# Two tiles of rows gathered ahead of GpSimd's wait for the inverse counts, and the store of these counts moved from ScalarE's queue to SyncE's

## The chip, the cores and the metric

The kernel runs on one core of a Trainium2 chip. The metric is device time in microseconds (us) of one execution, as a median of several runs. The core has TensorE (PE; its weight loads are PEld), VectorE (DVE), ScalarE (ACT), GpSimd (POOL) and SyncE (SP). SP does nothing but issue DMAs; ACT and POOL issue some too. Work is ordered by semaphores, written out by hand.

## The reference

```python
h = jnp.maximum(_layernorm(x, axis=-1), 0.0)          # x: 1250 x 768
seg = edge_type * n + dst                             # 20000 edges, 34 relations
agg = segment_sum(h[src], seg, num_segments=34 * n)
cnt = segment_sum(ones, seg, num_segments=34 * n)
mean = agg.reshape(34, n, -1) / maximum(cnt, 1.0).reshape(34, n, 1)
h1 = einsum('rni,rio->no', mean, W_rel) + h @ W_root + b_rgcn
xw = h1 @ W_gcn
deg = segment_sum(ones, dst, num_segments=n) + 1.0
dinv = rsqrt(deg); norm = dinv[src] * dinv[dst]
out = segment_sum(xw[src] * norm[:, None], dst, num_segments=n)
out = x + out + xw * (dinv * dinv)[:, None] + b_gcn
```

What matters here is the middle: for each relation the rows h[src] of its edges are summed by destination, divided by the count of the cell (destination, relation), and multiplied by the 768x768 weights of that relation.

## The kernel before

**First part.** The edges are sorted into tiles of 128 rows, each tile of one relation, through one-hot matmuls (`move_group`). Between these TensorE multiplies the ten node blocks of h by W_root (`root_half`); ScalarE copies each product out (`root_out`), and GpSimd adds it to the table `node_sums` in DRAM with an indirect DMA that accumulates (`add_root(b)`, line 448). Blocks 0 to 5 count on one semaphore, blocks 6 to 9 on `s_root2st`. VectorE turns the counts of the cells into inverse counts (`inv`, line 1052, 125 x 340 floats), and these are stored to the DRAM table `inverse_counts` by two DMAs (112 partitions and 13), in 1250 pieces of 34 floats, that is 136 bytes each. ScalarE issues them in line 692, behind `tile_hi(0, 0)`.

**The tile loop.** Some 136 tiles t follow, two to a pass of `pair(j)`, with buffer u = t % 2. For each tile:

- GpSimd gathers 128 rows of h twice with indirect DMAs (`gather_h`, lines 460 and 463: the first edge of a cell into `h_gathered`, the second into `h_gathered_too`), two tiles ahead, as soon as TensorE has merged the tile that used the buffer (`s_T`). It then adds an earlier tile's messages to `node_sums` (`add_messages`, line 473, from t = 2 on) and gathers the 128 inverse counts of tile t (`gather_inverse`, line 468, into `invbuf`).
- VectorE adds the two gathered halves (`rows_together`, line 1023), makes one-hots of destinations (lines 945 to 952, over the first 80 tiles), the matrix of equal destinations (line 1028) and the row numbers of the add (`sum_row`, line 1042), then, where the relation changes, the low part of the next weights (`split_next_lo`, line 771).
- TensorE merges equal destinations while it transposes (`tile_merge`, line 1266) and multiplies (`tile_product`, lines 1162 to 1164); over the first 80 tiles it also takes in VectorE's one-hots (`dst_move`, line 1252).
- ScalarE rounds the transposed tile (`tile_hi`, line 662), VectorE takes the rest (`tile_lo`, line 1058), and ScalarE copies the product out with the inverse count as scale (`tile_out`, line 678, waits for `invbuf`). Where the relation changes ScalarE rounds the weights that SyncE has loaded into `w_raw` (line 549, two halves).

**The order that counts here.** Each engine works in program order. GpSimd's is: add_root(0) to add_root(7); rows of tiles 0 and 1; add_root(8), add_root(9); a wait for the stored inverse counts (`s_invst`), for the spare rows (`s_spare`) and for the adds of blocks 6 to 9 (`s_root2st`); then the loop, whose first pass gathers rows of tile 2, inverse counts of tile 0, rows of tile 3, inverse counts of tile 1. SyncE's is: inputs, W_root, the bias rows, the first relation's weights, two small stores of zeros, then a loop of weight loads (line 390), each of which waits until both engines have split the weights before it (`s_whi`, `s_wlo`). VectorE's order at the start of the loop is `tile_lo(1)`, `rows_together(2)`, one-hots and `sum_row` of tile 0, the split of the second weights, `tile_lo(2)`, `rows_together(3)`, one-hots of tile 1. ScalarE's is `tile_hi(1)`, the split of the second weights, `tile_out(0)`, `tile_hi(2)`. TensorE's is merge of tile 1, product of tile 0, `dst_move` of tile 0, merge of tile 2, product of tile 1, `dst_move` of tile 1.

**The end.** After the last tile `node_sums` is loaded, multiplied by W_gcn, stored as `xw_rows`, gathered over the edges and summed by destination.

Of the kernel before, what the change touches and what calls it, by code (L numbers as in the profile page):

```python
# [5 lines left out]
def relational_gnn_kernel(  # L6
# [38 lines left out]
    R = W_rel.shape[0]  # L45
    ND, NB = 125, 10
    WIDE = 112
    PARTS = ((0, WIDE), (WIDE, ND))
# [43 lines left out]
    inv_dram = nc.dram_tensor("inverse_counts", (N * R, 1), f32, kind="Internal").ap()  # L92
    xw_dram = nc.dram_tensor("xw_rows", (N, D), f32, kind="Internal").ap()

    def nodes(ap):
        return ap.rearrange("(b d) f -> d b f", b=NB)

    def weights(ap):
        return ap.rearrange("(c p) n -> p c n", c=KC)

    with ExitStack() as ctx:
# [3 lines left out]
        def sem(name):  # L105
            return ctx.enter_context(nc.semaphore(name))
# [42 lines left out]
        def after_root(name, shape, dt, size):  # L149

            here = late_at[0]
            late_at[0] += -(-size // 32) * 32
            assert late_at[0] <= acc_at + 4 * LATE * D
            return nc.alloc_sbuf_tensor_at(name, shape, dt, offset=here)
# [82 lines left out]
        s_inv, s_invst = sem("inverse_ready"), sem("inverse_stored")  # L237
# [9 lines left out]
        s_T, s_hi, s_lo = sem("tile_transposed"), sem("tile_hi"), sem("tile_lo")  # L247
# [76 lines left out]
        inv = after_root("inverse", [ND, NB, R], f32, 4 * NB * R)  # L324
# [48 lines left out]
        @block.sync  # L373
        def _(sp):
            for n, a in enumerate((src, dst, edge_type)):
                sp.dma_start(edges_i[:, n, :], a.rearrange("(p t) -> p t", p=EP)).then_inc(s_edges, 16)
            for c in range(CHUNKS):
                for lo, hi in PARTS:
                    sp.dma_start(xt[lo:hi, 2 * c:2 * c + 2, :],
                                 nodes(x)[lo:hi, 2 * c:2 * c + 2, :]).then_inc(s_x[c], 16)  # L380
            for c in range(CHUNKS):
                sp.wait_ge(s_x[c], 32)
            sp.dma_start(wroot[:, :, :], weights(W_root)).then_inc(s_rootw, 16)
            sp.dma_start(sum_dram[0:N, :], b_rgcn.partition_broadcast(N)).then_inc(s_base, 16)

            def load_relation(r):
                if not isinstance(r, int):
                    sp.wait_ge(s_wlo, 2 * r)
                    sp.wait_ge(s_whi, 2 * r)
                sp.dma_start(wraw[:, :, :],  # L390
                             W_rel[bass.ds(r, 1), :, :].rearrange("o (c p) n -> p (o c) n", c=KC)
                             ).then_inc(s_wload, 16)

            load_relation(0)

            sp.wait_ge(s_zero, 1)
            sp.dma_start(h_dram[N:N + P, :].rearrange("p (k d) -> p k d", d=P),
                         selector[0][:, :].unsqueeze(1).broadcast_to((P, KC, P))).then_inc(s_hz, 16)  # L400
            sp.dma_start(sum_dram[N:N + P, :].rearrange("p (k d) -> p k d", d=P),
                         selector[0][:, :].unsqueeze(1).broadcast_to((P, KC, P))).then_inc(s_spare, 16)
            with sp.Fori(1, R) as r:
                load_relation(r)
            sp.wait_ge(s_wlo, 2 * R)
            sp.wait_ge(s_whi, 2 * R)
            sp.dma_start(wraw[:, :, :], weights(W_gcn)).then_inc(s_wload, 16)

            sp.wait_ge(s_both, tiles_done(sp) + 2)
            sp.sem_inc(s_passed)  # L410
            for lo, hi in PARTS:
                sp.dma_start(bgcn[lo:hi, :], b_gcn.partition_broadcast(hi - lo)).then_inc(s_bias, 16)
            sp.wait_ge(s_root2st, 16 * (NB - LATE))
            for u in range(2):
                sp.wait_ge(s_sc[u], tiles_done(sp) * 8)
                sp.sem_inc(s_passed)
            for g, (b0, b1) in enumerate(LOADS):
                if b0 == NB - LATE:
                    sp.wait_ge(s_dT, NB + 1)
                for lo, hi in PARTS:  # L420
                    sp.dma_start(acc[lo:hi, slot_of(b0):slot_of(b0) + b1 - b0, :],
                                 nodes(sum_dram[0:N, :])[lo:hi, b0:b1, :]).then_inc(s_suml[g], 16)
            for b in range(NB):
                sp.wait_ge(s_xw, b + 1)
                for lo, hi in PARTS:
                    sp.dma_start(xw_dram[b * ND + lo:b * ND + hi, :], acc[lo:hi, slot_of(b), :]).then_inc(s_xwst, 16)
            for b in range(NB):
                sp.wait_ge(s_fin, b + 1)
                for lo, hi in PARTS:
                    sp.dma_start(out[b * ND + lo:b * ND + hi, :], acc[lo:hi, b, :]).then_inc(s_out, 16)  # L430
            sp.wait_ge(s_out, 32 * NB)
# [3 lines left out]
        def _(pool):  # L435
# [10 lines left out]
            def add_root(b):  # L446
                pool.wait_ge(s_dev, b + 1)
                nc.gpsimd.indirect_dma_start(
                    sum_dram, bass.IndirectOffsetOnAxis(node_row[:, b:b + 1], 0), acc[:, b, :], None,
                    compute_op=ALU.add).then_inc(s_rootst if b < LATE else s_root2st, 16)  # L450
# [8 lines left out]
            def gather_h(t, u):  # L459
                nc.gpsimd.indirect_dma_start(  # L460
                    rows[u][:, :], None, h_dram,
                    bass.IndirectOffsetOnAxis(idx_src[:, t:t + 1], 0)).then_inc(s_rows[u], 16)
                nc.gpsimd.indirect_dma_start(  # L463
                    rows2[u][:, :], None, h_dram,
                    bass.IndirectOffsetOnAxis(idx_src2[:, t:t + 1], 0)).then_inc(s_rows2[u], 16)
# [11 lines left out]
            def pair(j):  # L477
                for u in range(2):
                    t = 2 * j + u
                    pool.wait_ge(s_T, t + 1)  # L480
                    gather_h(t + 2, u)
                    if t >= 2:
                        pool.wait_ge(s_evac, t - 1)
                        pool.wait_ge(s_sidx, t - 1)
                        if t >= 3:
                            pool.wait_ge(s_sc[1 - u], 16 * ((t - 1) // 2))
                        add_messages(u)
                    gather_inverse(t, u)
# [3 lines left out]
                gather_h(u, u)  # L492
            add_root(HELD)
            add_root(HELD + 1)
            pool.wait_ge(s_invst, 32)
            pool.wait_ge(s_spare, 16)
            pool.wait_ge(s_root2st, 16 * (NB - LATE))
# [46 lines left out]
        def _(act):  # L544
# [92 lines left out]
            for i in range(GROUPS // 2):  # L637
# [5 lines left out]
                b = EARLY + i // 2  # L643
# [43 lines left out]
                    tile_out(2 * j + u, u, j)  # L687

            tile_hi(0, 0)
            act.wait_ge(s_inv, 1)  # L690
            for lo, hi in PARTS:
                act.dma_start(inv_dram.rearrange("(b d r) o -> d b (r o)", b=NB, r=R)[lo:hi, :, :],
                              inv[lo:hi, :, :]).then_inc(s_invst, 16)
            act.wait_ge(s_deg, 1)
            nc.scalar.activation(deg[:, 1, :], deg[:, 0, :], ACT.Sqrt).then_inc(s_sdeg, 1)
            every_pair(act, pair)
# [674 lines left out]
```

## Time and profile before

| | before |
|---|---|
| median of 3 runs | 1662.83 us (1660.46 to 1665.43) |
| the profiled execution | 1661.28 us, its span 1659.5 us |
| PE busy | 1529.6 us (92%) |
| DVE busy | 1087.6 us (66%) |
| POOL busy | 933.1 us (56%) |
| ACT busy | 527.9 us (32%) |
| chain that ended last, by engine | PE 62%, DMA 17%, DVE 9%, issue 5%, POOL 4% |

The page gives each engine's busy time and the chain of work that ended last, followed back from the end: at each step to what released it. "Issue" is time in which an engine waited for nothing that the profile shows. What the change touches lies at 186 to 240 us of the span, between the first part and the tile loop.

### The profile page before, as it was taken

How to read it: one execution, taken by the hardware profiler on the slowest of the kernel's cores; microseconds unless marked ns; L12 is line 12 of the kernel's file. 1: busy time of each engine (PE TensorE's matmuls, PEld its weight loads, DVE VectorE, ACT ScalarE, POOL GpSimd, SP SyncE). 2: the span in 40 equal slices, each digit the busy share in tenths (PEclk: the TensorE clock that was granted, in tenths of full speed). 3: DMA queues.
4: the chain of work that ended last, by engine and by line, in shares of the span. 5: the costliest groups of instructions: out<-in, count | busy, mean ns of one | idle time of the engine just before them, and what ended most of it. 6: DMA issues, size and time to landing. Idle time of an engine off the chain costs nothing.

```text
span 1659.5 us, 33650 instructions
## 1 busy us (share of the span) xinstructions
PE 1529.6 (92%) x8866; PEld 1349.7 (81%) x8867; DVE 1087.6 (66%) x2338; ACT 527.9 (32%) x635; POOL 933.1 (56%) x738
## 2 busy tenths in 40 slices
PE   0899879999999999999999999999999939799998
PEld 0577669999999999999999989999999939655554
DVE  9899846666666666666665565565565532388887
ACT  7578323433343333333333432333332302000000
POOL 0110346666666566666666676776676550377764
PEclk9999989999999999999999999999999969899999
DMA  8611368888878887888788888888888751489997
GB/s 224 167 40 35 92 195 202 206 219 229 206 202 229 223 204 200 234 217 208 201 237 212 209 210 248 207 205 249 225 207 244 164 121 55 159 304 306 320 310 260
DMA packets 103485, 339.64 MB, mean 205 GB/s; under 512 B 19576, under 2 KB 21487, under 8 KB 103450
## 3 DMA queue, kind: packets, MB, share of 16 engines
q0 software_dynamic: 63136, 229.68, 54.8%
q1 hardware_dynamic: 37495, 105.55, 19.1%
q10 hardware_dynamic: 2819, 4.01, 0.9%
q8 instruction: 13, 0.21, 0.0%
q14 instruction: 22, 0.18, 0.0%
HBM read 269.38 MB, written 73.63 MB: 207 GB/s over the span
## 4 chain that ended last, share of the span: by engine, by line
PE 62%; DMA 17%; DVE 9%; issue 5%; POOL 4%; ACT 1%; DVEq 1%; ACTq 0%; SPq 0%; POOLq 0%
PE psY L1162 13%; PE psY L1164 12%; PE psY L1163 12%; DMA node_sums<-y_out,sum_row 11%; PE psT L1266 8%; PE psY L1329 7%; PE psT L1329 3%; DMA w_raw<-xw_rows,idx_xw 2%; PE psY L1208 2%; PE psT L1252 2%; DVE oh_c L929 1%; POOL invbuf L468 1%; DVE oh_hi L921 1%; DMA h_gathered_too<-h_rows,idx_src 1%; POOL h_gathered L460 1%
## 5 line engine op out<-in xcount | busy, mean ns | idle before, releaser
L1162 PE MATMUL psY<-w_ring,a_hi 128*128 (+1 forms) x1752 | 611.6, 349 | 0.0
L1164 PE MATMUL psY<-w_ring,a_lo 128*128 (+1 forms) x1752 | 589.2, 336 | 0.0
L1163 PE MATMUL psY<-w_ring,a_hi 128*128 (+1 forms) x1752 | 588.7, 336 | 0.0
L473 POOL DMA_INDIRECT node_sums<-y_out,sum_row x136 | 230.0, 1691 | 237.8 <-DVE sum_row L1042 168.4
L1162 PEld LDWEIGHTS psY<-w_ring,a_hi 128*128 128x128 f32 (+1 forms) x1752 | 332.3, 190 | 0.0
L1163 PEld LDWEIGHTS psY<-w_ring,a_hi 128*128 128x128 f32 (+1 forms) x1752 | 330.8, 189 | 0.0
L1164 PEld LDWEIGHTS psY<-w_ring,a_lo 128*128 128x128 f32 (+1 forms) x1752 | 329.5, 188 | 0.0
L678 ACT ACTIVATE y_out<-psY,invbuf 128x768 f32<-128x768 f32 x136 | 122.5, 901 | 625.9 <-PE psY L1164 406.9
L1058 DVE TENSOR_TENSOR a_lo<-psT,a_hi 128x768 fp32r<-128x768 f32 x137 | 130.9, 955 | 215.6 <-ACT a_hi L662 213.8
L520 POOL DMA_INDIRECT w_raw<-xw_rows,idx_xw x162 | 153.2, 946 | 138.7 <-DMA xw_rows<-acc 76.8
L1266 PE MATMUL psT<-same_dst,h_gathered 128*128 128x128 f32 x1644 | 213.8, 280 | 15.3 <-DVE same_dst L1028 8.8
L460 POOL DMA_INDIRECT h_gathered<-h_rows,idx_src x138 | 181.2, 1313 | 80.9 <-PE psT L1266 38.3
L1266 PEld LDWEIGHTS psT<-same_dst,h_gathered 128*128 128x128 f32 x1644 | 198.0, 193 | 25.4 <-DVE same_dst L1028 20.7
L771 DVE TENSOR_TENSOR w_ring<-w_raw,w_ring 128x2304 f32 (+1 forms) x70 | 176.0, 2555 | 47.5 <-ACT w_ring L549 25.2
L463 POOL DMA_INDIRECT h_gathered_too<-h_rows,idx_src x138 | 163.6, 1186 | 42.0 <-issue 39.6
L468 POOL DMA_INDIRECT invbuf<-inverse_counts,idx_cell x136 | 161.2, 1185 | 41.4 <-issue 41.4
L1023 DVE TENSOR_TENSOR h_gathered<-h_gathered,h_gathered_too 128x768 f32<-128x768 f32 x138 | 131.2, 951 | 60.8 <-DMA h_gathered_too<-h_rows,idx_src 60.1
L1329 PE MATMUL psY<-w_raw,selector 128*125 128x384 f32 x432 | 151.6, 493 | 12.2 <-DMA w_raw<-xw_rows,idx_xw 11.4
L549 ACT CAST w_ring<-w_raw 128x2304 f32 (+1 forms) x70 | 145.2, 2123 | 31.6 <-issue 24.8
L1329 PEld LDWEIGHTS psY<-w_raw,selector 128*125 128x125 f32 x432 | 80.9, 190 | 74.5 <-issue 12.5
L662 ACT CAST a_hi<-psT 128x768 fp32r<-128x768 f32 x137 | 109.5, 799 | 95.9 <-PE psT L1266 95.6
L1128 DVE TENSOR_TENSOR x_nodes<-psY,x_nodes 125x768 f32 x108 | 103.4, 957 | 29.1 <-PE psY L1329 21.2
(228 smaller groups left out, 1400.4 us busy)
## 6 DMA issues: line engine op xcount, KB each, us to landing
w_raw<-in_L_gnn_W_rel_dram SPq DMA_DIRECT2D x34, 2304.0 KB
node_sums<-in_L_gnn_b_rgcn_dram SPq DMA_DIRECT2D x1, 3750.0 KB
x_nodes<-in_x_dram SPq DMA_DIRECT2D x5, 672.0 KB
h_rows<-h_gathered ACTq DMA_DIRECT2D x10, 336.0 KB
xw_rows<-acc SPq DMA_DIRECT2D x10, 336.0 KB
out_dram<-acc SPq DMA_DIRECT2D x10, 336.0 KB
acc<-node_sums SPq DMA_DIRECT2D x4, 672.0 KB
w_raw<-xw_rows,idx_xw POOLq DMA_INDIRECT x162, 4.5
```

What stands on the lines that cost most here:

```text
L460: nc.gpsimd.indirect_dma_start(rows[u][:, :], None, h_dram, bass.IndirectOffsetOnAxis(idx_src[:, t:t + 1], 0)).then_inc(s_rows[u], 16)
L463: nc.gpsimd.indirect_dma_start(rows2[u][:, :], None, h_dram, bass.IndirectOffsetOnAxis(idx_src2[:, t:t + 1], 0)).then_inc(s_rows2[u], 16)
L468: nc.gpsimd.indirect_dma_start(invbuf[u][:, :], None, inv_dram, bass.IndirectOffsetOnAxis(idx_cell[:, t:t + 1], 0)).then_inc(s_invg[u], 16)
L473: nc.gpsimd.indirect_dma_start(sum_dram, bass.IndirectOffsetOnAxis(sum_row[u][:, 0:1], 0), ysb[u][:, :], None, compute_op=ALU.add).then_in ...
L520: nc.gpsimd.indirect_dma_start(rows6[:, u, :], None, xw_dram, bass.IndirectOffsetOnAxis(idx_xw[:, w:w + 1], 0)).then_inc(s_g6[u], 16)
L549: nc.scalar.copy(dest(cs), wraw[:, cs, :]).then_inc(s_whi, 1)
L771: V.tensor_tensor(dest(1, cs), wraw[:, cs, :], dest(0, cs).bitcast(f32), ALU.subtract).then_inc(s_wlo, 1)
L1162: mm(o, hi, w_hi(c, h), start=(c == 0), stop=False)
L1163: mm(o, hi, w_lo(c, h), start=False, stop=False)
L1164: last = mm(o, lo, w_hi(c, h), start=False, stop=(c == KC - 1))
L1266: last = mm(tview(0, P)[:, c, :], rows[u][:, c * P:(c + 1) * P], same[u][:, :], start=True, stop=True)
L1329: last = mm(agg_psum(u % 3)[:, h, :], selector[u % 3][:, 0:ND], rows6[:, u, :][:, h * HALF:(h + 1) * HALF], start=True, stop=True)
```

## The change

1. GpSimd gathers the rows of tiles 2 and 3 behind add_root(9) and ahead of the three waits. Each pair of gathers waits for its tile's buffer (`s_T` 1, then 2) as before. In `pair(0)` these two calls drop out; nothing else of the loop changes.
2. The two DMAs that store the inverse counts go from ScalarE's program (behind `tile_hi(0, 0)`) to SyncE's, in front of the loop that begins with the second weight load. SyncE waits there until VectorE has made them (`s_inv`).

```diff
@@ SyncE
             sp.dma_start(sum_dram[N:N + P, :].rearrange("p (k d) -> p k d", d=P),
                          selector[0][:, :].unsqueeze(1).broadcast_to((P, KC, P))).then_inc(s_spare, 16)
+            sp.wait_ge(s_inv, 1)
+            for lo, hi in PARTS:
+                sp.dma_start(inv_dram.rearrange("(b d r) o -> d b (r o)", b=NB, r=R)[lo:hi, :, :],
+                              inv[lo:hi, :, :]).then_inc(s_invst, 16)
             with sp.Fori(1, R) as r:
                 load_relation(r)
@@ GpSimd
                 for u in range(2):
                     t = 2 * j + u
-                    pool.wait_ge(s_T, t + 1)
-                    gather_h(t + 2, u)
                     if t >= 2:
+                        pool.wait_ge(s_T, t + 1)
+                        gather_h(t + 2, u)
                         pool.wait_ge(s_evac, t - 1)
...
             add_root(HELD)
             add_root(HELD + 1)
+            for u in range(2):
+                pool.wait_ge(s_T, u + 1)
+                gather_h(u + 2, u)
             pool.wait_ge(s_invst, 32)
@@ ScalarE
             tile_hi(0, 0)
-            act.wait_ge(s_inv, 1)
-            for lo, hi in PARTS:
-                act.dma_start(inv_dram.rearrange("(b d r) o -> d b (r o)", b=NB, r=R)[lo:hi, :, :],
-                              inv[lo:hi, :, :]).then_inc(s_invst, 16)
             act.wait_ge(s_deg, 1)
```

GpSimd's order before, from the last adds of root blocks to tile 1 of the loop. `first_root_blocks_stored`, `other_root_blocks_stored` and `inverse_stored` are `s_rootst`, `s_root2st` and `s_invst`; `tile_transposed` is `s_T`.

```order
L448 DMA node_sums<-acc,node_row 1378x768 [waits dense_evacuated] x2
L460 DMA h_gathered<-h_rows,idx_src 128x768 [waits other_root_blocks_stored,tile_transposed,spare_rows_stored,inverse_stored]
L463 DMA h_gathered_too_65<-h_rows,idx_src_64 128x768
L468 DMA invbuf<-inverse_counts,idx_cell 128x1
L460 DMA h_gathered<-h_rows,idx_src 128x768 [waits tile_transposed]
L463 DMA h_gathered_too_66<-h_rows,idx_src_64 128x768
L468 DMA invbuf<-inverse_counts,idx_cell 128x1
```

GpSimd's order now, the same stretch (the code's lines stand four further down):

```order
L452 DMA node_sums<-acc,node_row 1378x768 [waits dense_evacuated] x2
L464 DMA h_gathered<-h_rows,idx_src 128x768 [waits tile_transposed]
L467 DMA h_gathered_too_65<-h_rows,idx_src_64 128x768
L464 DMA h_gathered<-h_rows,idx_src 128x768 [waits tile_transposed]
L467 DMA h_gathered_too_66<-h_rows,idx_src_64 128x768
L472 DMA invbuf<-inverse_counts,idx_cell 128x1 [waits other_root_blocks_stored,spare_rows_stored,inverse_stored]
L472 DMA invbuf<-inverse_counts,idx_cell 128x1
```

The four row gathers stand ahead of the waits for the stores, and the two gathers of inverse counts follow these waits back to back.

SyncE's order before, from the first weight load into the loop (line 390 is the load, 399 and 401 the stores of zeros):

```order
L390 DMA w_raw<-in_L_gnn_W_rel_dram 128x6x768
L399 DMA h_rows<-selector 768x1x128 [waits zero_rows_made]
L401 DMA node_sums<-selector 768x1x128
L403 UNCONDITIONAL_BRANCH
L403 ISA
L390 ISA [waits w_hi_ready,w_lo_ready]
L390 DMA w_raw<-in_L_gnn_W_rel_dram 128x6x768
```

SyncE's order now:

```order
L390 DMA w_raw<-in_L_gnn_W_rel_dram 128x6x768
L399 DMA h_rows<-selector 768x1x128 [waits zero_rows_made]
L401 DMA node_sums<-selector 768x1x128
L405 DMA inverse_counts<-inverse 112x10x34 [waits inverse_ready]
L405 DMA inverse_counts<-inverse 13x10x34
L407 UNCONDITIONAL_BRANCH
L407 ISA
L390 ISA [waits w_hi_ready,w_lo_ready]
L390 DMA w_raw<-in_L_gnn_W_rel_dram 128x6x768
```

The store now stands in SyncE's queue between the zeros and the second weight load, behind a wait for VectorE.

## Rows read from the trace of the kernel before

**Rows 1.** Chain that ended last, by time: start us, us, what, 203 to 240

```profile
205.86 14.01 DMA inverse_counts<-inverse
...
221.49 4.77 DMA h_gathered_too<-h_rows,idx_src
...
239.05 0.46 PE psT L1252 x4
```

**Rows 2.** Timeline, GpSimd: start us, us, line, operation, [idle before <-releaser]

```profile
191.85 0.98 POOL L463 DMA_INDIRECT h_gathered_too<-h_rows,idx_src  x1 [0.30 <-issue]
...
205.13 2.00 POOL L448 DMA_INDIRECT node_sums<-acc,node_row  x1 [5.70 <-ACT acc L616]
220.18 1.00 POOL L460 DMA_INDIRECT h_gathered<-h_rows,idx_src  x1 [13.05 <-DMA inverse_counts<-inverse]
...
222.77 0.94 POOL L468 DMA_INDIRECT invbuf<-inverse_counts,idx_cell  x1 [0.30 <-issue]
```

**Rows 3.** One line's instructions: line 448 over the whole run, its ten adds

```profile
DMA to landing us min/median/max: 10.3/11.5/14.2
```

**Rows 4.** The same for line 448 at 185 to 189 us alone: add_root(7)

```profile
L448 POOL DMA_INDIRECT node_sums<-acc,node_row x1: 1984/1984/1984, 185.8 to 185.8; - x1
...
DMA to landing us min/median/max: 11.0/11.0/11.0
```

**Rows 5.** The same for line 448 at 204 to 206 us: add_root(9)

```profile
DMA to landing us min/median/max: 14.2/14.2/14.2
```

**Rows 6.** The same for `h_rows` at 191 to 193 us: tile 0's second gather

```profile
DMA to landing us min/median/max: 6.8/6.8/6.8
```

**Rows 7.** Timeline, VectorE

```profile
195.66 2.27 DVE L1052 RECIPROCAL inverse<-inverse 125x340 f32<-125x340 f32 x1
...
202.72 1.82 DVE L1023 TENSOR_TENSOR h_gathered<-h_gathered,h_gathered_too 128x768 f32<-128x768 f32 x2
...
231.35 5.03 DVE L771 TENSOR_TENSOR w_ring<-w_raw,w_ring 128x2304 f32 x2 [1.65 <-issue]
...
236.29 0.95 DVE L1058 TENSOR_TENSOR a_lo<-psT,a_hi 128x768 fp32r<-128x768 f32 x1
```

**Rows 8.** Timeline, TensorE

```profile
228.25 0.74 PE L1252 MATMUL psT<-oh_hi,oh_v 125*128 125x168 f16 x4 [11.32 <-DVE oh_v L952]
...
237.77 0.34 PE L1164 MATMUL psY<-w_ring,a_lo 128*128 x1
```

**Rows 9.** Timeline, ScalarE and its queue

```profile
205.51 1.94 ACTq L692 DMA_DIRECT2D inverse_counts<-inverse  x2
...
214.79 4.13 ACT L549 CAST w_ring<-w_raw 128x2304 f32 x2 [4.09 <-DMA w_raw<-in_L_gnn_W_rel_dram]
226.51 0.90 ACT L678 ACTIVATE y_out<-psY,invbuf 128x768 f32<-128x768 f32 x1 [7.59 <-DMA invbuf<-inverse_counts,idx_cell]
231.72 0.81 ACT L662 CAST a_hi<-psT 128x768 fp32r<-128x768 f32 x1 [4.31 <-PE psT L1266]
```

**Rows 10.** Timeline, SyncE's queue

```profile
22.32 13.19 SPq L390 DMA_DIRECT2D w_raw<-in_L_gnn_W_rel_dram  x1
```

**Rows 11.** The same, 195 to 250 us (two weight loads and the wait between them)

```profile
202.97 33.94 SPq L390 DMA_DIRECT2D w_raw<-in_L_gnn_W_rel_dram  x2
```

**Rows 12.** Stretches: us, busy us (count) PE PEld DVE ACT POOL, PEclk, DMA share, GB/s

```profile
204.00:210.00 6.00, 4.02 (x26) 3.86 (x26) 1.49 (x2) 1.92 (x4) 2.00 (x1) 0.82 0.99 321
210.00:216.00 6.00, 6.00 (x33) 5.84 (x32) 0.96 (x1) 1.91 (x2) 0.00 (x0) 0.90 0.70 176
216.00:222.00 6.00, 0.93 (x6) 0.61 (x4) 0.00 (x0) 2.92 (x2) 1.51 (x2) 0.96 0.19 31
222.00:228.00 6.00, 0.00 (x0) 0.00 (x0) 1.65 (x5) 0.90 (x1) 4.78 (x5) 0.50 0.75 213
```

**Rows 13.** The same for a stretch among the first 80 tiles and one behind them

```profile
400.00:450.00 50.00, 49.55 (x322) 47.12 (x322) 33.00 (x81) 14.36 (x14) 32.43 (x25) 1.00 0.85 235
...
950.00:1000.00 50.00, 47.50 (x298) 45.63 (x297) 27.73 (x48) 14.95 (x15) 35.91 (x26) 1.00 0.83 220
```

## The prediction

> **What bounds the kernel now.** I read the chain that ended last first. Over the tile loop it is TensorE's matmuls, and in the stretch of the change it leaves TensorE: through the store of the inverse counts, from 205.86 for 14.01 us, so to 219.87; then the row gathers of tile 2, landed at 221.49 + 4.77 = 226.26; then VectorE's work on them; and back to TensorE at 239.05 [rows 1]. The timelines of the engines say what that costs. GpSimd has issued its last add of a root block at 207.13 and sits idle for 13.05 us behind the store [rows 2]. TensorE is idle for 11.32 us until 228.25, so from the end of tile 0's product at 216.93, for one-hots that VectorE makes behind the rows of tile 2 [rows 8]. From 239.05 on it is close to full (49.55 of 50 us) up to about tile 80, and a little less behind that (47.50 of 50), where the chain runs in turns over the scatter adds [rows 13]. Every wait in the loop is for another step of the loop, none for a fixed point of time, so what TensorE gains at 239.05 I carry to the end unchanged.
>
> **What GpSimd really waits for.** The chain names the store, but the waits are three. The add of root block 9, issued at 205.13, takes 14.2 us to land, that is until 219.33 [rows 2, 5], 0.54 us ahead of the store. So moving the store alone would be worth about half a microsecond: the add would hold GpSimd instead. The move of the gathers is what takes the rows off both.
>
> **The gathers.** Nothing is added in number: four row gathers and two inverse gathers stand in another order. Now GpSimd ends add_root(9) at 207.13; the merge of tile 0 is done by 206, so the pair for tile 2 is issued from 207.4 and its second gather at about 208.7 (0.30 between issues and about 1 us each, [rows 2]); the pair for tile 3 waits for the merge of tile 1 (about 209.9) and is out by 212.3. They then lie in GpSimd's DMA queue behind the add. What such a place costs is shown once: add_root(7), issued at 185.80, landed 11.0 us later, at 196.8 [rows 4], and tile 0's second gather, issued at 191.85, took 6.8 us and landed at 198.65 [rows 2, 6], 1.9 us behind that add, while the same gather in an empty queue took 4.77 [rows 1]. I read this as: rows behind an add land 1.9 us after it. When does add_root(9) land? The ten adds took 10.3 to 14.2 us with a median of 11.5 [rows 3]. The 14.2 is this very one, and it is the only one that had the inverse store beside it; that store is now gone by then, but the four gathers (4 x 384 KB) are there instead. I take the median, 216.6, so rows of tile 2 at 218.5. Bounds: 205.13 + 10.3 + 1.9 = 217.3 and 205.13 + 14.2 + 1.9 = 221.2; and, if the queue did not hold them at all, 208.7 + 4.8 = 213.5. Bandwidth as a cross-check: from 204 to 222 the DMA engines were busy for 6 x (0.99 + 0.70 + 0.19) = 11.3 us, and 1.57 MB more at 321 GB/s take 4.9 us, which ends at 220.2 for all four gathers [rows 12]; tile 2's are the first half. It agrees.
>
> **What follows the rows.** VectorE's sequence behind the landing is fixed: 226.26 landed, 239.05 TensorE goes on, 12.8 us, with both halves of the weight split (231.35 for 5.03 us) inside [rows 1, 7]. Rows at 218.5 instead of 226.26 move it by 7.7 us: the split begins at 223.6 and TensorE goes on at 231.3. **This is the gain, 7.7 us**, if three other arrivals stay ahead:
> - TensorE itself. From the one-hots to the end of the next product it needed 228.25 to 238.1, 9.9 us, part of that at the lower of its two clock levels: the granted share was 0.50 over 222 to 228, after it had stood idle [rows 8, 12]. The idle time shrinks from 11.3 to about 3.6 us, so the clock can only do as well or better. From 220.5 that ends at 230.4, 0.9 us ahead of 231.3. Hidden, and if it were to stay low for 3 us longer than before, it would cost about 0.6.
> - The inverse counts. GpSimd passes its waits at 216.6 (the add, if the store is earlier) and issues at 216.9; the same gather went from 222.77 to ScalarE's start at 226.51, 3.7 us [rows 2, 9]. So tile_out(0) at about 221, after the last gathers before it in the queue. tile_hi(2) follows at 223 or 224, and VectorE wants it at 228.6 (before: 236.29, [rows 7]). Slack over 4 us. With the add at 219.33 it is 2 us less, still hidden.
> - The second weights. Their rounding started at 214.79 for 4.13 us [rows 9]; VectorE now wants the first half at 223.6. Slack over 6 us.
>
> **The store.** The inverse counts are ready at 197.93 [rows 7], so SyncE passes its new wait there. What is queued behind it is the second weight load, issued at 202.97 before [rows 11], once VectorE's split of the first weights was done, before 202.72 [rows 7]. The two issues of the store took 1.94 us on ScalarE's queue [rows 9]: SyncE is through at about 200, and the load is issued as before. I cost the wait at nothing, and its cover is those 2.9 us. The store's pieces fall into 200 to 204. The gathers of tiles 0 and 1 land at 198.65 and some 2 us later, and VectorE takes them from 202.72 [rows 6, 7], so they have 2 us or more to spare. On ScalarE 1.94 us of issue go, ahead of tile_hi(1), which waited for TensorE anyway: nothing. Can the load suffer from standing behind the store in one queue? From below, nothing: the store is over by 204. From above, the store needs its whole 14.0 us (198 to 212) and the load moves none of its bytes until then: 212 + (214.79 - 202.97) = 223.8. Then ScalarE's rounding (4.13) ends at 227.9, tile_out(0) (0.90) at 228.8, tile_hi(2) (0.81) at 229.6 [rows 9], VectorE starts tile_lo(2) 1.0 us late, and the gain is 6.7. I take nothing, since add and loads, not the 0.17 MB of the store, filled the queues in the rows of its 14 us [rows 12].
>
> The Trainium skill (DMA: Bandwidth & Descriptors, Queues, rings and completion order) states that a DMA engine takes descriptors of one queue in order and goes round-robin between queues; by that rule the load cannot overtake the store any more, as it could from two queues, and the sum would give the 6.7 of the upper bound at worst. No row here shows a load behind small pieces on one queue.
>
> **The sum.** Against the profiled execution: 1661.28 - 7.7 = 1653.6. That execution stands 1.55 below the median of the three runs, so for a median: 1662.83 - 7.7 = **1655.1 us**. With the bounds of the add, 1653.9 and 1657.8. Something like 0.3%, 5 us, is what a measurement of this kernel can tell from no change; its own three runs lie 5 us apart.
>
> **Rivals.**
> - Rows not held by the queue. For it: gather and add have different targets, and the rule for tile 0 is read from one case. Against: the one case is clear. Rows at 213.5 make TensorE the next bound (216.93 + 9.9 = 226.8), or the inverse counts, if the add still lands at 219.33: 219.6 + 3.7, then 0.90 and 0.81 on ScalarE [rows 9], then 2.8 on VectorE (as from 236.29 to 239.05, [rows 1, 7]) give 227.8. Gains 12.2 and 11.2: 1650.6 and 1651.6. Chance 0.13.
> - A smaller gain, under 5 us. The add lands later still, held by the weight load and four gathers (DMA share 0.99 over 204 to 210, [rows 12]), or the weights do. Each us of the add beyond 14.2 costs one: with 2 more the gain is 3.0, 1659.8. Chance 0.14.
> - The gain is lost later, or the stall is only renamed. For it: behind tile 80 the chain runs over scatter adds, and TensorE has 2.5 us of idle in 50 [rows 13]. Against: adds count tiles, too, not time. 1662.8, chance 0.08.
> - Slower, by one mechanism: SyncE's queue. One weight load's issue there held SyncE for 13.19 us, behind earlier transfers [rows 10]. If the store takes 14.0 us and the load's issue is then held as long again, the load starts at 225.2 and lands at 237.0; rounding in two halves to 241.1, VectorE's second half (2.5, half of 5.03) 241.1 to 243.6 against 236.38 before [rows 7]: 7.2 us later, 1670.0. It decides from a landing of the weights at about 230; up to 222.8 it costs nothing. Against it: the 0.17 MB. Chance 0.05.
>
> **How the numbers follow.** The forecast (rows behind the add, gain 5 to 9) has 0.60, the rivals 0.13, 0.14, 0.08 and 0.05. Faster by over 0.3%: 0.60 + 0.13, less a little for the spread of the medians, 0.72. Within 0.3%: 0.14 + 0.08 and that little, 0.23. Slower: 0.05. The range leaves out the slower case, the lost gain and a little of the smaller one (0.17 in all): 1650.3 to 1660.5.
>
> **What would show it.** In the new trace: the pair of tile 2 issued at 207 to 209, landing at 217 to 221, right behind the add (held by the queue) or near 213 (not held); TensorE's gap behind the product of tile 0 down from 11.3 to 3 to 5 us; GpSimd's wait ended by the add of root blocks and not by the store; the store landed before 212; ScalarE's rounding of the second weights still near 215; VectorE's split begun near 223.6; TensorE going on near 231.3, and from there the same pace per tile up to the end. A rounding start beyond 222.8, or a landing of the rows beyond 224, would make the prediction wrong.

## The result, and the profile after

| | before | changed |
|---|---|---|
| median of 15 runs | 1662.26 us | 1654.65 us |
| lowest to highest | 1656.45 to 1666.14 | 1651.61 to 1659.30 |
| ratio, 95% interval | | 0.9962 (0.9950 to 0.9974) |
| the profiled execution, its span | 1661.28, 1659.5 | 1658.94, 1657.1 |
| PE busy | 1529.6 (92%) | 1525.9 (92%) |

By the ratio the change takes 0.38%, 6.3 us. The two medians lie 7.6 us apart; the forecast was 7.7 us.

The chain of the changed kernel, in order of time, answers to [rows 1]:

```profile
207.76 11.64 DMA h_gathered_too<-h_rows,idx_src
219.50 0.96 DVE h_gathered L1026
...
226.97 2.55 DVE w_ring L774
...
232.19 0.46 PE psT L1255 x4
```

The store of the inverse counts has left the chain. The row gather of tile 2 now stands on it with 11.64 us from issue to landing, against 4.77 before. GpSimd's timeline (to set beside [rows 2]) shows why that is no loss, since it is issued 13.7 us earlier:

```profile
204.15 2.00 POOL L452 DMA_INDIRECT node_sums<-acc,node_row  x1 [5.70 <-ACT acc L623]
206.46 1.00 POOL L464 DMA_INDIRECT h_gathered<-h_rows,idx_src  x1 [0.30 <-issue]
207.76 0.98 POOL L467 DMA_INDIRECT h_gathered_too<-h_rows,idx_src  x1 [0.30 <-issue]
...
218.32 0.94 POOL L472 DMA_INDIRECT invbuf<-inverse_counts,idx_cell  x1 [7.07 <-DMA node_sums<-acc,node_row]
```

The last row answers the question of the three waits: what ends GpSimd's wait is now the add of root block 9, not the store. The instructions of line 452 (add_root) at 204 to 206 us, beside [rows 5]:

```profile
L452 POOL DMA_INDIRECT node_sums<-acc,node_row x1: 2001/2001/2001, 204.2 to 204.2; - x1
...
DMA to landing us min/median/max: 13.4/13.4/13.4
```

So the add lands at 217.55 and the rows of tile 2 at 219.40, 1.9 us behind it. TensorE's timeline (beside [rows 8]), then SyncE's queue and ScalarE's rounding of the second weights (beside [rows 9 to 11]):

```profile
206.41 1.57 PE L1269 MATMUL psT<-same_dst,h_gathered 128*128 128x128 f32 x12 [1.98 <-issue]
...
221.40 0.74 PE L1255 MATMUL psT<-oh_hi,oh_v 125*128 125x168 f16 x4 [7.03 <-DVE oh_v L955]
...
232.19 0.46 PE L1255 MATMUL psT<-oh_hi,oh_v 125*128 125x168 f16 x4 [0.42 <-DVE oh_v L955]
```

```profile
196.99 1.12 SPq L405 DMA_DIRECT2D inverse_counts<-inverse  x2
202.01 28.06 SPq L390 DMA_DIRECT2D w_raw<-in_L_gnn_W_rel_dram  x2
```

```profile
203.03 0.81 ACT L623 ACTIVATE acc<-psY 125x768 f32<-125x768 f32 x1 [6.93 <-PE psY L1211]
...
215.39 4.12 ACT L556 CAST w_ring<-w_raw 128x2304 f32 x2 [6.57 <-DMA w_raw<-in_L_gnn_W_rel_dram]
...
256.97 0.90 ACT L685 ACTIVATE y_out<-psY,invbuf 128x768 f32<-128x768 f32 x1 [0.30 <-PE psY L1167]
```

**A ruler for what follows.** ScalarE's copy of root block 9 starts at 203.03 here and at 204.01 before: the parts ahead, which the change doesn't touch, differ by 1 us from one execution to the next. So I measure the stretch from there to ScalarE's copy-out of tile 4, here 256.97 - 203.03 = 53.9 us. The same two instructions of the kernel before, in ScalarE's timeline:

```profile
204.01 0.81 ACT L616 ACTIVATE acc<-psY 125x768 f32<-125x768 f32 x1 [6.93 <-PE psY L1208]
...
263.83 0.90 ACT L678 ACTIVATE y_out<-psY,invbuf 128x768 f32<-128x768 f32 x1 [0.56 <-PE psY L1164]
```

That is 59.8 us: the change takes 5.9 us off the stretch. The two profiled spans differ by 2.4 us only, but the medians by 7.6. The profiled execution of the change, at 1658.94 us, is the second longest of its 15, 4.3 us above their median; that of the kernel before is 1.0 us below its own. In this pair the changed kernel is 6.2 us ahead at the copy-out of tile 76 (849.92 against 856.10) and gives 3.8 us back behind it, where TensorE isn't full in either (48.52 of 50 us before and 49.03 after over 1000 to 1050). One profile of each is no measure of some microseconds there.

### The profile page after: what moved, and what is told of

Its sections match the earlier page's. It is cut to its first block, busy times and chain, and to the rows that moved or that the text cites. A ratio compares the mean times of both kernels' runs of the same rounds, so it can differ in the third digit from the quotient of the medians.

```text
span 1657.1 us, 33649 instructions
## 1 busy us (share of the span) xinstructions
PE 1525.9 (92%) x8866; PEld 1345.4 (81%) x8867; DVE 1086.8 (66%) x2338; ACT 527.8 (32%) x635; POOL 928.7 (56%) x738
## 4 chain that ended last, share of the span: by engine, by line
PE 57%; DMA 18%; DVE 11%; issue 6%; POOL 4%; DVEq 1%; ACT 1%; ACTq 0%; SPq 0%; POOLq 0%
DMA node_sums<-y_out,sum_row 12%; PE psY L1165 12%; PE psY L1167 12%; PE psY L1166 12%; PE psT L1269 7%; PE psY L1332 6%; DMA w_raw<-xw_rows,idx_xw 3%; PE psT L1332 3%; DVE oh_c L932 2%; PE psY L1211 2%; DVE oh_hi L924 2%; PE psT L1255 2%; POOL invbuf L472 2%; DMA h_gathered_too<-h_rows,idx_src 1%; DVE oh_v L927 1%
## 5 line engine op out<-in xcount | busy, mean ns | idle before, releaser
L1332 PE MATMUL psY<-w_raw,selector 128*125 128x384 f32 x432 | 152.4, 495 | 12.7 <-DMA w_raw<-xw_rows,idx_xw 11.8
L1332 PEld LDWEIGHTS psY<-w_raw,selector 128*125 128x125 f32 x432 | 81.0, 190 | 75.7 <-issue 13.7
```

What stands on the lines that cost most here:

```text
L1332: last = mm(agg_psum(u % 3)[:, h, :], selector[u % 3][:, 0:ND], rows6[:, u, :][:, h * HALF:(h + 1) * HALF], start=True, stop=True)
```

## The experiments

Eight kernels. "Mark" is ScalarE's copy of root block 9, "stretch" the ruler above. Each ratio is to the kernel before on the same chip; the kernel before has a median of 1662.60 us beside experiments 1 to 4 and 1661.65 beside 5 to 8, so kernels are compared by their ratios and stretches.

| kernel | stretch, us | median, us | ratio (95%) |
|---|---|---|---|
| before | 59.8 | | 1 |
| the change | 53.9 | 1654.65 | 0.9962 (0.9950 to 0.9974) |
| 1 gathers only | 54.8 | 1654.84 | 0.9951 (0.9934 to 0.9967) |
| 2 store only | 59.2 | 1661.55 | 0.9994 (0.9982 to 1.0006) |
| 3 tile 2 ahead of the add | 51.5 | 1651.71 | 0.9934 (0.9918 to 0.9951) |
| 4 and counts early | 48.6 | 1650.60 | 0.9922 (0.9907 to 0.9937) |
| 5 wait for the adds later | 53.9 | 1656.13 | 0.9972 (0.9961 to 0.9983) |
| 6 store four times | 61.8 | 1662.12 | 1.0008 (0.9993 to 1.0022) |
| 7 store eight times | 73.4 | 1677.90 | 1.0101 (1.0080 to 1.0121) |
| 8 tile 2, then counts | 49.2 | 1650.75 | 0.9946 (0.9929 to 0.9964) |

### 1 and 2: which half of the change gives the gain

Experiment 1 takes the store back to ScalarE's queue:

```diff
@@ SyncE
-            sp.wait_ge(s_inv, 1)
-            for lo, hi in PARTS:
-                sp.dma_start(inv_dram..., inv[lo:hi, :, :]).then_inc(s_invst, 16)
@@ ScalarE
             tile_hi(0, 0)
+            act.wait_ge(s_inv, 1)
+            for lo, hi in PARTS:
+                act.dma_start(inv_dram..., inv[lo:hi, :, :]).then_inc(s_invst, 16)
```

> The kernel of the change with the store of the inverse counts back on ScalarE's queue (only the row gathers are moved). The mark used in all of these runs is the stretch from ScalarE's copy of root block 9 to its copy-out of tile 4: 59.8 us before, 53.9 us with the whole change. Theory (the row gathers give the gain, and their landing stands behind the add of root block 9 in GpSimd's queue): rows of tile 2 land about 1.9 us behind that add, which takes 13.4 to 14.2 us, so 0 to 1 us later than with the whole change; stretch 54 to 55 us, time 5 to 6 us under the kernel before. Rival (the store's place gives it): the gain is gone or under 2 us, stretch 58 to 60 us. Side question: with the store in a queue of its own again, ScalarE's rounding of the second weights starts about where it did before (10.8 us behind the copy of root block 9; 12.4 with the whole change) if the shared queue cost the load anything, and at 12.4 still if the four gathers did.

Stretch 54.8 us, ratio 0.9951 (8.1 us, where I had expected 5 to 6): the gathers alone give the gain. The stretch is 0.8 us longer than with the change because the add takes 14.1 us instead of 13.4. GpSimd now waits for the store, and ScalarE's copy-out of tile 0 is 3.5 us later against the mark than with the change (22.0 against 18.5 us), without a price to match:

```profile
223.96 0.94 POOL L468 DMA_INDIRECT invbuf<-inverse_counts,idx_cell  x1 [11.44 <-DMA inverse_counts<-inverse]
```

Rounding of the second weights starts 10.9 us behind the mark (12.4 with the change), which by the expectation speaks for a cost of the shared queue. Experiment 2 doesn't bear that out. It is the kernel before with the store on SyncE alone:

```diff
@@ SyncE
+            sp.wait_ge(s_inv, 1)
+            for lo, hi in PARTS:
+                sp.dma_start(inv_dram..., inv[lo:hi, :, :]).then_inc(s_invst, 16)
             with sp.Fori(1, R) as r:
@@ ScalarE
-            act.wait_ge(s_inv, 1)
-            for lo, hi in PARTS:
-                act.dma_start(inv_dram..., inv[lo:hi, :, :]).then_inc(s_invst, 16)
```

> The kernel before with the store moved to SyncE alone. Theory (the add of root block 9 holds GpSimd at almost the same time as the store): GpSimd's wait ends with the add of the root block instead of the store, 13 to 14.2 us behind the add's issue; stretch 58.5 to 59.8 us, time within 1.5 us of the kernel before. Rival (the store was the bound, as the chain names it): stretch 54 us, 5 us or more faster.

0.9994, stretch 59.2. GpSimd's wait is renamed, as the prediction had it:

```profile
219.33 1.00 POOL L464 DMA_INDIRECT h_gathered<-h_rows,idx_src  x1 [12.52 <-DMA node_sums<-acc,node_row]
```

Here the store shares SyncE's queue and rounding starts 10.5 us behind the mark, sooner than in any other run. So the 1.5 us by which the change delays the weights show neither with the shared queue alone nor with the gathers alone, only where both are there. What makes them up I can't say; they cost nothing, since 18.7 us would still have been in time (experiment 6).

### 3: do the rows stand behind the add

```diff
             add_root(HELD)
-            add_root(HELD + 1)
-            for u in range(2):
-                pool.wait_ge(s_T, u + 1)
-                gather_h(u + 2, u)
+            pool.wait_ge(s_T, 1)
+            gather_h(2, 0)
+            add_root(HELD + 1)
+            pool.wait_ge(s_T, 2)
+            gather_h(3, 1)
```

> The kernel of the change with the two gathers for tile 2 issued ahead of the add of root block 9, the waits as they were. Theory (rows wait in the queue behind the add): the second gather of tile 2 lands 5 to 8 us after its issue instead of 11.6, so near 213 to 214 us; the add lands 3 us later than with the change, near 220 to 221, the inverse counts behind it hold ScalarE's copy-out of tile 0 to about 224.5, and TensorE goes on near 228.5 instead of 232.2: stretch 50 to 51.5 us, 3 us faster than the change. Rival (the rows land when the load on the DMA engines of 204 to 216 us is over, whatever stands ahead in the queue): rows of tile 2 still land at 217 or later, and the stretch is 53 us or more.

The second gather of tile 2, in the instructions on `h_rows` at 203 to 210 us:

```profile
DMA to landing us min/median/max: 6.9/6.9/6.9
```

Issued at 206.15, it lands at 213.1; with the change 11.6 us from 207.76. The same bytes move beside the same weight load, and the place in GpSimd's queue is another. Experiment 8 has a second sign that it is the queue: there the rows of tile 3 are issued behind the add of root block 9, the second gather at 214.59, 3.6 us behind the add's issue, and they land at 223.9, again 1.9 us behind the add (222.05). TensorE's gap in front of tile 0's one-hots goes (0.56 us instead of 7.03) and comes back as 4.21 us one step later, behind the inverse counts, as expected:

```profile
215.09 0.47 PE L1256 MATMUL psT<-oh_hi,oh_v 125*128 125x168 f16 x4 [0.56 <-DVE oh_v L956]
...
227.57 0.74 PE L1256 MATMUL psT<-oh_hi,oh_v 125*128 125x168 f16 x4 [4.21 <-DVE oh_v L956]
```

```profile
220.66 1.04 POOL L472 DMA_INDIRECT invbuf<-inverse_counts,idx_cell  x1 [8.65 <-DMA node_sums<-acc,node_row]
```

### 4: take the inverse counts off the add as well

Against experiment 3:

```diff
             add_root(HELD)
+            pool.wait_ge(s_invst, 32)
+            for u in range(2):
+                gather_inverse(u, u)
             pool.wait_ge(s_T, 1)
             gather_h(2, 0)
             add_root(HELD + 1)
             pool.wait_ge(s_T, 2)
             gather_h(3, 1)
-            pool.wait_ge(s_invst, 32)
-            pool.wait_ge(s_spare, 16)
-            pool.wait_ge(s_root2st, 16 * (NB - LATE))
@@ pair, t >= 2, behind gather_h(t + 2, u)
+                        if t == 2:
+                            pool.wait_ge(s_spare, 16)
+                            pool.wait_ge(s_root2st, 16 * (NB - LATE))
@@ pair, the counts of tiles 0 and 1 drop out
-                    gather_inverse(t, u)
+                        gather_inverse(t, u)             # in "if t >= 2"
```

> As the run before, and besides the inverse counts of tiles 0 and 1 are gathered behind the add of root block 8, where their store has landed, and the wait for the adds of root blocks stands ahead of the first add of messages. Theory: nothing of tile 0 waits for the add any more; what bounds is the rows of tile 2 at 213 to 214, then VectorE's split of the second weights, whose rounding starts at 215.4 (second half done 219.5), so TensorE goes on at 226 to 227 and the stretch is 47.5 to 49.5 us, 5 to 6 us faster than the change, 11 to 12 faster than before (1650 to 1651). Rival (gains at the start of the loop are lost behind tile 80): stretch as said, but the time stays within 2 us of the change's. Other side: if the add's 3 us later landing holds the first add of messages and with it VectorE's row numbers, the stretch is 52 us or more.

Stretch 48.6 us and 1650.6 us, ratio 0.9922: the lowest ratio here. Its interval lies below the change's. Only the first accumulate into `node_sums` needs the adds of root blocks, so that is where their wait belongs. TensorE goes on 23.7 us behind the mark, 12.8 us behind the rows of tile 2 (214.3) as before, so the rows bound again. Its idle time there is 2.54 us:

```profile
227.05 0.47 PE L1259 MATMUL psT<-oh_hi,oh_v 125*128 125x168 f16 x4 [2.54 <-DVE oh_v L959]
227.47 1.58 PE L1273 MATMUL psT<-same_dst,h_gathered 128*128 128x128 f32 x12
```

### 5: is GpSimd's wait for the add worth anything in the change

```diff
             pool.wait_ge(s_invst, 32)
-            pool.wait_ge(s_spare, 16)
-            pool.wait_ge(s_root2st, 16 * (NB - LATE))
@@ pair, t >= 2, behind gather_h(t + 2, u)
+                        if t == 2:
+                            pool.wait_ge(s_spare, 16)
+                            pool.wait_ge(s_root2st, 16 * (NB - LATE))
```

> The kernel of the change with GpSimd's waits for the adds of root blocks and for the spare rows moved behind the first gathers of inverse counts, to the first add of messages. Theory (with the change, the inverse counts are 3 us early for what needs them; the rows of tile 2 bound): ScalarE's copy-out of tile 0 starts 1 to 2 us earlier, TensorE goes on at the same point, stretch from ScalarE's copy of root block 9 to its copy-out of tile 4 still 53 to 54.5 us (53.9 with the change), time within 1.5 us of the change's. Rival (the wait for the add is the bound now, as GpSimd's idle 7.1 us before the inverse gathers suggests): 3 us or more off the stretch.

Stretch 53.9 us, as with the change: the 7.07 us of idle on GpSimd cost nothing. One part missed. GpSimd issues the counts 6.8 us sooner against the mark, but ScalarE's copy-out doesn't come sooner (18.5 us behind the mark in both). I read this as the queue again: the small gathers now stand behind an add and four row gathers:

```profile
212.05 0.95 POOL L472 DMA_INDIRECT invbuf<-inverse_counts,idx_cell  x1 [0.31 <-issue]
```

```profile
222.01 0.90 ACT L686 ACTIVATE y_out<-psY,invbuf 128x768 f32<-128x768 f32 x1 [1.98 <-DMA invbuf<-inverse_counts,idx_cell]
```

The copy-out comes 10.0 us behind the issue, against 3.7 us before the change [rows 2, 9] and 3.2 us with it (218.32 to 221.55).

### 6 and 7: the slower rival, made real

The store is repeated on SyncE's queue, three or seven further times, into tables that nobody reads; everything else is the change.

```diff
             for lo, hi in PARTS:
                 sp.dma_start(inv_dram..., inv[lo:hi, :, :]).then_inc(s_invst, 16)
+            for extra in extra_dram:                     # 3 tables, or 7
+                for lo, hi in PARTS:
+                    sp.dma_start(extra..., inv[lo:hi, :, :]).then_inc(s_extra, 16)
             with sp.Fori(1, R) as r:
```

> The kernel of the change with the store of inverse counts made four times on SyncE's queue, three of them into tables that nobody reads: it prices small pieces ahead of the second weight load. By the change's trace (store issued at 197.0, landed at about 202) each further store may take 1 to 2 us of issue and some 2.5 us to drain. Theory (a load stands behind all small pieces on its queue, and the slack for the second weights is 6 to 7 us): ScalarE's rounding starts 16 to 21 us behind its copy of root block 9 (12.4 with the change), the stretch stays within 1 us of 53.9, time within 2 us of the change's. Rival (small pieces cost the load nothing): rounding starts at 12 to 13 us still.

> The same with eight stores. Theory: the load moves behind them by 10 to 20 us, so rounding starts 24 to 33 us behind the copy of root block 9; from 19.8 on (a start at 222.8 in the prediction) each us costs one us or nearly, so the stretch grows to 58 to 67 us, and the kernel becomes 3 to 12 us slower than the change: this would be the slower rival made real, and shows its threshold. Rival (small pieces cost the load nothing, or drain beside it): stretch 54 us.

SyncE's queue with four stores, and with eight:

```profile
199.57 14.02 SPq L411 DMA_DIRECT2D extra_counts<-inverse  x5
214.03 22.26 SPq L392 DMA_DIRECT2D w_raw<-in_L_gnn_W_rel_dram  x2
```

```profile
199.48 24.84 SPq L411 DMA_DIRECT2D extra_counts<-inverse  x13
224.76 23.04 SPq L392 DMA_DIRECT2D w_raw<-in_L_gnn_W_rel_dram  x2
```

Both expectations priced this too low, by the same mistake: they had issue at 1 to 2 us a store. With four stores the stretch was to stay within 1 us of 53.9, and it is 61.8. Once the first is on its way, SyncE itself is held: with the change the weight load is issued 1.0 us ahead of the mark, with three stores more 10.4 us behind it (mark at 203.63), so 3.8 us for each, and with seven more 21.3 us behind it (203.48), 3.2 us for each. Rounding starts 24.3 us behind the mark with four stores and 36.0 with eight. ScalarE's rows with four and with eight, then VectorE's with four:

```profile
227.92 4.14 ACT L563 CAST w_ring<-w_raw 128x2304 f32 x2 [18.51 <-DMA w_raw<-in_L_gnn_W_rel_dram]
```

```profile
239.44 4.12 ACT L563 CAST w_ring<-w_raw 128x2304 f32 x2 [29.12 <-DMA w_raw<-in_L_gnn_W_rel_dram]
```

```profile
230.70 5.03 DVE L781 TENSOR_TENSOR w_ring<-w_raw,w_ring 128x2304 f32 x2 [8.12 <-ACT w_ring L563]
235.65 0.95 DVE L1068 TENSOR_TENSOR a_lo<-psT,a_hi 128x768 fp32r<-128x768 f32 x1
```

They give the threshold. `tile_lo(2)` starts 7.7 us behind the start of rounding here, and with eight stores too (239.44 to 247.16): VectorE begins its split 2.8 us after ScalarE begins to round, and its two halves take 5.0 us. With the change it started at 229.43, so rounding could have started up to 221.7, 18.7 us behind the mark. The prediction's 222.8 is 18.8 us behind the mark of its profile, nearly the same, but by luck: it counted back 5.8 us along ScalarE's path alone instead of 7.7, and from a `tile_lo(2)` that was 1.8 us too early. My expectation of experiment 7 turned it into 19.8 by setting it against the mark of the other execution. Beyond the threshold one us costs one us, and something on top. With four stores 24.3 - 18.7 = 5.6, and TensorE goes on 5.6 us later against the mark than with the change (34.8 against 29.2), but the stretch grows by 7.9. The further 2.3 us are the clock's:

```profile
238.40 0.74 PE L1262 MATMUL psT<-oh_hi,oh_v 125*128 125x168 f16 x4 [6.52 <-DVE oh_v L962]
238.94 2.84 PE L1276 MATMUL psT<-same_dst,h_gathered 128*128 128x128 f32 x12
```

After 6.52 us of idle the twelve matmuls of the merge take 2.84 us, in experiment 4 after 2.54 us of idle 1.58; the granted share was 0.70 over 240 to 246 us. With eight stores the same sum holds: 36.0 - 18.7 = 17.3, TensorE goes on 17.3 us later against the mark, and the stretch is 19.4 longer:

```profile
249.91 0.74 PE L1262 MATMUL psT<-oh_hi,oh_v 125*128 125x168 f16 x4 [19.27 <-DVE oh_v L962]
```

These two runs also say something on why the add of root block 9 is slow. Its landing with eight stores, in the instructions of line 459 at 204 to 206 us, where the weight load comes 20 us after it:

```profile
DMA to landing us min/median/max: 11.6/11.6/11.6
```

12.4 us with four, 13.4 with the change and in experiment 5, 13.6 in experiment 2, 14.1 in experiment 1 and 14.2 before, the two that have the store beside it. So the store is worth 0.5 to 0.8 us. Experiment 2 has no gathers beside the add and the store is over by then; what is left is the weight load, issued 2 us ahead of it. Where the add came 5.2, 5.6 and 7.7 us behind the load (experiments 3, 4 and 8), it took 12.5, 11.8 and 11.1 us. This points to the load, without proving it: each figure is one add in one execution, and with eight stores the third add, far from any weight load, took 13.2 us.

### 8: rows before counts

Against experiment 4:

```diff
             add_root(HELD)
-            pool.wait_ge(s_invst, 32)
-            for u in range(2):
-                gather_inverse(u, u)
             pool.wait_ge(s_T, 1)
             gather_h(2, 0)
+            pool.wait_ge(s_invst, 32)
+            for u in range(2):
+                gather_inverse(u, u)
             add_root(HELD + 1)
```

> As the run with the inverse counts gathered early, but with the rows of tile 2 issued first and the two gathers of inverse counts between them and the add of root block 9. Theory: rows of tile 2 are issued 0.6 us earlier and no longer share their start with the counts, so they land about 10 us behind the copy of root block 9 instead of 10.9; VectorE's split then waits for ScalarE's rounding of the second weights (16.5 us behind that copy), stretch 47.5 to 48.5 us against 48.6, time 1649 to 1651. Rival (the rows are set by the load on the DMA engines, not by the order): no difference. Other side: the counts come late enough to hold tile 1's copy-out: stretch over 49.5.

The rows land 9.8 us behind the mark instead of 10.9, and TensorE goes on 23.0 us behind it instead of 23.7, as expected. The stretch is 49.2 us all the same, 0.6 longer than in experiment 4. TensorE's rows, beside those of experiment 4:

```profile
227.20 0.69 PE L1259 MATMUL psT<-oh_hi,oh_v 125*128 125x168 f16 x4 [2.88 <-DVE oh_v L959]
227.69 2.84 PE L1273 MATMUL psT<-same_dst,h_gathered 128*128 128x128 f32 x12
```

The merge takes 2.84 us instead of 1.58, at the lower of the clock's two levels (the granted share was 0.50 over 228 to 230, against 1.00 over the same stretch in experiment 4): 1.3 us lost, against 0.7 gained by the order. Whether the clock fell because TensorE was idle for 2.88 us instead of 2.54 isn't shown. The length of the pause alone doesn't decide it: ahead of the merge of tile 1 TensorE is idle for 1.98 us in every run, and the merge takes 1.57 us with the change but 2.49 before:

```profile
207.37 2.49 PE L1266 MATMUL psT<-same_dst,h_gathered 128*128 128x128 f32 x12 [1.98 <-issue]
```

The ratios of 4 and 8 (0.9922 and 0.9946) have overlapping intervals, so I don't rank them.

## Why the prediction was right, and where a term was off

The mechanism held: the move of the gathers gives the gain, the rows then wait for the add in GpSimd's queue, and the gain reaches the end. One term of the sum was mis-sized, one of the signs was missed, and one bound was worked out wrongly.

- **What GpSimd waits for.** Right. Experiment 2 ends the wait with the add instead of the store and measures 0.9994; the trace of the change names the add too. The chain of before named only the one of two waits that came last, by 0.54 us.
- **Rows behind an add land 1.9 us after it.** Right to the tenth (217.55 and 219.40). Experiment 3 has 6.9 us instead of 11.6 with the add behind the gathers, and experiment 8 the same 1.9 us for rows issued much later behind the add, which makes the queue the cause. The first rival, rows not held, fell.
- **When the add lands. This is the term that was mis-sized.** I took the median of ten adds, 11.5 us, and it took 13.4. The bounds, 10.3 and 14.2, held it. The reason I gave for the 14.2 of before, the store beside it, covers only 0.5 to 0.8 us of it: with the store out of the way it is 13.6 (experiment 2), and without the weight load beside it 11.6 (experiment 7). The load beside the add was in the rows; I should have taken the one add that had it, 14.2, less little. By this the gain in the stretch was 5.9 us and not 7.7.
- **VectorE's fixed sequence of 12.8 us.** Right: 219.40 to 232.19 is 12.8.
- **What stays hidden.** Right for all three, narrowly for TensorE. It was idle for 0.42 us only in front of 232.19, so the product of tile 1 was nearly as late as VectorE (I had 0.9). From the one-hots to the end of that product it needed 10.4 us (221.40 to 231.77), not 9.9: that the clock can only do as well or better with a shorter pause was wrong. The counts are late by 3.5 us more in experiment 1 at no visible cost, and experiment 5 shows GpSimd's 7.07 us of idle to be worth nothing. The slack of the weights was 6.3 us (215.39 against 221.7), where I had over 6.
- **TensorE's gap. A sign that was missed.** I had it down from 11.3 to 3 to 5 us, and it was 7.03. The late add is 1.9 us of the difference. Another 1.6 us is that tile 0's product ended earlier against the mark (11.3 us behind it, 12.9 before), since in the profile of before the merge of tile 1 ran at the lower clock level (2.49 us against 1.57, the row of 207.37 above). I took the end of that product over from the one profile. It cost nothing, as TensorE waited for the rows in any case.
- **The store on SyncE.** Nothing, as forecast: its issue took 1.12 us and the load left at 202.01, 1.0 us ahead of the mark, as before (202.97 and 204.01). The upper bound, a load that waits 14 us for the store, did not come about: rounding started at 215.39, not at 223.8. Its price was worked out wrongly: I followed ScalarE alone and left out VectorE's split. By the 7.7 us of experiments 6 and 7 a rounding start at 223.8 puts `tile_lo(2)` at 231.5, 2.9 us late and not 1.0, so the gain of that bound is 4.8 us and not 6.7. The mechanism of the slower rival exists, though, and at another place than I had it: with further stores it is the issue on SyncE that is held, 3.2 to 3.8 us for each. The price that I put on it was too low too: from the start of rounding to the end of VectorE's split I had 6.6 us and it takes 7.8, and the lower clock level adds 2.1 to 2.3 us to the stretch.
- **The gain reaches the end.** Right. Over the kernels the stretch and the time move together: -11.2 us of stretch and 0.9922 (-13.0 us) in experiment 4, +13.6 and 1.0101 (+16.8) in experiment 7. From tile 4's copy-out to tile 76's all profiles lie within 1 us of each other.
- **The number.** 1655.1 forecast, 1654.65 measured. It is closer than its parts. The stretch gave 5.9 us where 7.7 were forecast, the ratio says 6.3, and only the difference of the medians, over runs that scatter by 9.7 us (before) and 7.7 us (changed), says 7.6.

## What to carry to other kernels

When the profile names one transfer at the end of a wait, look up when the others that the same engine waits for there landed; the second may be half a microsecond behind the first, and then moving the named one gives nothing (0.9994 here). Work that needs none of the awaited transfers goes ahead of the wait, and ahead of slow adds in the same queue, since here a gather behind an accumulating DMA landed 1.9 us after it. Each wait goes to the first instruction that really needs it. Moving a wait alone gave nothing (experiment 5); together with rows and counts issued ahead of the add (experiments 3 and 4) it took another 5.4 us off the stretch, nearly as much again as the change itself. When the landing of a transfer is a term of the sum, take it from the row with the same neighbours, not from the median of its kind.

## What the runs showed of the hardware that I had not expected

- A store in 1250 pieces of 136 bytes cost its issuing engine 1.1 to 2.0 us where it stood alone, but SyncE was held for 3.2 to 3.8 us by each further one.
- Two gathers of 128 single numbers reach ScalarE 10.0 us after their issue when they stand behind row gathers and an add in GpSimd's queue, and 2.4 to 3.7 us in the kernel before, the change and experiments 1 to 3, where they were issued after the add had landed.
- TensorE's granted clock can outweigh a gain of 0.7 us: after 2.54 us of idle the merge ran in 1.58 us, after 2.88 us in 2.84 us, and the later start won. That is one execution of each, and the same pause of 1.98 us was followed by 2.49 us in one profile and by 1.57 in another.
- The accumulating DMA of 125 rows of root block 9 landed after 13.4 to 14.2 us with a 2304 KB weight load issued 2 us ahead of it (five kernels), and after 12.4 and 11.6 us with that load 9 and 20 us behind it (and further stores beside it).
